# Softmax sums of a cross-attention kernel: across partitions on DVE, and the DVE queue in another order

## The chip, the core and the metric

The kernel runs on one core of a Trainium2 chip. Five engines work side by side: TensorE (PE, matmuls; its weight loads are listed as PEld), VectorE (DVE), ScalarE (ACT), GpSimd (POOL) and SyncE (SP), which here only issues the DMAs. Each takes its own instructions in order; semaphores join them. The metric is the device time of one execution in microseconds (us); lower is better.

## What is computed

A gated cross-attention of 8 batches, 56 queries and 1500 context rows, with 32 query heads over 8 key and value heads, and a gated feed-forward network behind it. The attention takes nearly all of the time:

```python
q = (query @ wq).reshape(b, tq, HQ, D)          # 8 x 56, 32 heads of 128
k = (key @ wk).reshape(b, tk, HKV, D)           # 8 x 1500, 8 heads of 128
v = (value @ wv).reshape(b, tk, HKV, D)
k = jnp.repeat(k, REP, axis=2)                  # REP = 4
v = jnp.repeat(v, REP, axis=2)
scores = jnp.einsum('bqhd,bkhd->bhqk', q * (1.0 / jnp.sqrt(D)), k)
probs = jax.nn.softmax(scores, axis=-1)
out = jnp.einsum('bhqk,bkhd->bqhd', probs, v).reshape(b, tq, HQ * D)
return out @ wo
```

## The kernel before

**Precision.** Every factor of a matmul is held as two parts, a rounded one (`_hi`) and the remainder (`_lo`), and a product takes three matmuls (lines 976 to 978: hi x hi, hi x lo, lo x hi). ACT makes the rounded part, DVE or GpSimd the remainder.

**Loops.** The 8 key and value heads are worked in two groups `g` of four. In a group, all 8 batches follow one another, and in each batch the four heads `p` = 0 to 3; so there are 64 steps `s`. A step has R = 224 columns (4 query heads x 56 queries). The 1500 context rows lie in 12 chunks of 125 partitions, and scores stand transposed: context rows on partitions, queries on columns. So the maximum and the sum of a softmax row go across partitions.

**One step on TensorE** (`body`, line 1097): the keys of the *next* step in three parts (`k_use`, 128 x 500 each, banks 6, 7, 6: the third part waits until DVE has made the remainder of the first, line 1012); in even steps the values of this step and the next in 12 chunks (`values`, 125 x 256, a ring of the four banks 2 to 5, so that the fifth chunk waits for the first remainder `v_lo`, line 1040); the scores of the next step (`scores`, banks 0 to 5); and the weighting of the values by this step's probabilities (`weigh`), which ends with two matmuls by a matrix of ones, rounded sums and their remainder (lines 1077 and 1078). They leave the row sums on all partitions beside the result.

**One step on DVE** (`body`, line 861): three `subtract` of the maximum from the scores, into SBUF, with the key remainders `k_lo_use` of the next step between and behind them; `row_sum` over the exponentials of each partition; in even steps the 12 value remainders `v_lo_use`; then `max_use` and `spread_max`: the maximum over chunks, 32 x 32 transposes, a reduce, four small copies that gather the quarters (line 813), four reduces, a broadcast copy and a transpose back (7 us in all); then `out_use`: the reciprocal of the sums (line 848) and the multiply of the weighted values (line 850).

**The others.** ACT: the rounded keys `k_hi_use`, exponentials `exp_use`, rounded probabilities `probs_hi`, rounded values `v_hi_use`, the rounded sums `sums_hi`, and `take_w`, which copies the weighted values and sums from bank 7 to SBUF (it waits for `weigh` and for `out_use` of the step before; the next keys' second part waits for it). GpSimd: the remainders of the probabilities (three a step), of the sums (`sums_lo`), of the queries, and in the third step of a batch the six remainders of the next batch's context. SP: the loads of context and weights, and at the change of group four `exchange`s, which store a quarter of the attention result and load queries in its place, each as soon as the multiply of its step in the last batch is done.

The last pair of steps has code of its own in each engine's `body` (`then == LAST`): two banks for the values, and the last maximum between their remainders.

## Time and profile before

| | before |
|---|---|
| median of 3 runs | 1988.09 us (1983.01 to 1997.3) |
| the profiled execution | 1987.27 us, of which the span from first to last instruction is 1985.5 us |
| granted TensorE clock, mean | 0.977 of full speed |
| PE, PEld busy | 1872.8 us (94%), 1707.7 us (86%) |
| DVE, ACT, POOL busy | 1313.1 us (66%), 883.9 us (45%), 829.1 us (42%) |

Matmuls overlap each other in the records, so PE's busy time says little; where TensorE stands still is read from idle times and from the starts of its matmuls. The loops over steps run from about 110 to 1775 us.

### The profile page before, as it was taken

Reading aid. Unit: us, or ns where it says so; the run is one execution under the profiler, and the core shown is the slowest. Engines: PE = TensorE matmul, PEld = TensorE weight load, DVE = VectorE, ACT = ScalarE, POOL = GpSimd, SP = SyncE. Lnnn points to the kernel's source line nnn. Section 1 sums busy time; section 2 is a strip of 40 time slices with the busy share of each in tenths; the row PEclk is TensorE's granted clock in tenths of the full one; section 3 lists DMA queues with packets and bytes.
Section 4 is the critical chain, followed back from the end, with each engine's and each line's share of the span. In section 5 each row is a group of like instructions: output and inputs, shape, how many; then the busy total and the mean of one; then the engine's idle time right before and its main releaser. Section 6 shows DMA issues by size and latency. Waiting matters only on the chain.

```text
span 1985.5 us, 32957 instructions
## 1 busy us (share of the span) xinstructions
PE 1872.8 (94%) x12692; PEld 1707.7 (86%) x12692; DVE 1313.1 (66%) x2038; ACT 883.9 (45%) x1372; POOL 829.1 (42%) x457
## 2 busy tenths in 40 slices
PE   7999999999999999998899999999999999998988
PEld 6888888888899988898888889988888888887765
DVE  2156777777777676765777777766776767774455
ACT  3435454444535454435444443545444545443232
POOL 3225353452525352526445252535253535434352
PEclk9999999999999999999999999999999999999989
DMA  4511001010101010104301010101010100103300
GB/s 164 203 42 31 32 21 41 2 60 0 62 0 62 0 62 0 52 1 147 117 6 58 0 62 0 62 0 62 0 62 0 29 33 21 43 1 114 121 32 19
DMA packets 21617, 90.45 MB, mean 46 GB/s; under 512 B 2938, under 2 KB 2938, under 8 KB 19012
## 3 DMA queue, kind: packets, MB, share of 16 engines
q1 hardware_dynamic: 21572, 89.83, 13.1%
q8 instruction: 31, 0.51, 0.1%
q14 instruction: 14, 0.11, 0.0%
HBM read 81.56 MB, written 8.26 MB: 45 GB/s over the span
## 4 chain that ended last, share of the span: by engine, by line
PE 47%; DVE 30%; issue 12%; ACT 8%; POOL 1%; DMA 1%; DVEq 1%; SPq 0%
PE banks L976 16%; PE banks L977 16%; PE banks L978 15%; DVE mx L801 10%; DVE w_sb L848 5%; ACT p_sb L593 4%; DVE p_sb L831 3%; DVE row_mx L817 2%; DVE all_mx L813 2%; DVE quad_mx L809 2%; ACT k_hi L567 2%; DVE turned L804 2%; DVE turned L822 1%; DVE k_lo L787 1%; DVE rs L837 1%
## 5 line engine op out<-in xcount | busy, mean ns | idle before, releaser
L461 POOL TENSOR_TENSOR pt<-p_sb,pt 125x896 fp32r<-125x896 f32 x192 | 417.3, 2174 | 430.1 <-ACT pt L598 430.1
L976 PE MATMUL banks<-wv_hi,cx_hi 128*125 128x256 f32 x1536 | 434.8, 283 | 8.1 <-DVE v_lo L793 8.1
L977 PE MATMUL banks<-wv_lo,cx_hi 128*125 128x256 f32 x1536 | 432.9, 282 | 0.0
L978 PE MATMUL banks<-wv_hi,cx_lo 128*125 128x256 f32 x1536 | 431.7, 281 | 0.0
L976 PE MATMUL banks<-cx_hi,wk_hi 128*128 128x500 f32 (+1 forms) x832 | 339.4, 408 | 72.5 <-DVE k_lo L787 72.5
L793 DVE TENSOR_TENSOR v_lo<-banks,v_hi 125x256 fp32r<-125x256 f32 x384 | 156.8, 422 | 273.9 <-ACT v_hi L573 273.3
L977 PE MATMUL banks<-cx_lo,wk_hi 128*128 128x500 f32 (+1 forms) x832 | 334.5, 402 | 0.0
L978 PE MATMUL banks<-cx_hi,wk_lo 128*128 128x500 f32 (+1 forms) x832 | 334.3, 402 | 0.0
L430 POOL TENSOR_TENSOR cx_lo<-stage,cx_hi 128x1000 fp32r<-128x1000 f32 (+2 forms) x105 | 267.6, 2567 | 87.7 <-ACT cx_hi L527 78.4
L976 PEld LDWEIGHTS banks<-wv_hi,cx_hi 128*125 128x125 f32 x1536 | 288.4, 188 | 11.3 <-DVE v_lo L793 9.2
L977 PEld LDWEIGHTS banks<-wv_lo,cx_hi 128*125 128x125 f32 x1536 | 287.6, 187 | 1.7
L978 PEld LDWEIGHTS banks<-wv_hi,cx_lo 128*125 128x125 f32 x1536 | 287.0, 187 | 0.0
L976 PEld LDWEIGHTS banks<-cx_hi,wk_hi 128*128 128x128 f32 (+1 forms) x832 | 160.8, 193 | 119.3 <-DVE k_lo L787 82.5
L454 POOL TENSOR_TENSOR qs_lo<-qo,qs_hi 128x224 fp32r<-128x224 f32 x64 | 42.8, 669 | 508.8 <-ACT qs_hi L581 508.8
L573 ACT ACTIVATE v_hi<-banks 125x256 fp32r<-125x256 f32 x384 | 145.6, 384 | 243.4 <-PE banks L978 237.2
L593 ACT ACTIVATE p_sb<-p_sb 125x896 f32<-125x896 f32 x192 | 182.3, 950 | 156.5 <-DVE p_sb L831 156.4
L976 PE MATMUL banks<-pt,v_hi 125*128 125x224 f32 (+2 forms) x856 | 243.9, 285 | 6.3 <-DVE v_lo L780 4.6
L978 PE MATMUL banks<-pt,v_lo 125*128 125x224 f32 (+2 forms) x856 | 244.0, 285 | 0.0
L977 PE MATMUL banks<-pt,v_hi 125*128 125x224 f32 (+2 forms) x856 | 243.1, 284 | 0.0
L801 DVE TENSOR_REDUCE mx<-banks 125x224 f32<-125x1792 f32 (+1 forms) x128 | 196.5, 1535 | 56.3 <-PE banks L978 56.3
L787 DVE TENSOR_TENSOR k_lo<-banks,k_hi 128x500 fp32r<-128x500 f32 x192 | 129.6, 675 | 142.3 <-ACT k_hi L567 142.3
L976 PE MATMUL banks<-qs_hi,k_hi 128*125 128x224 f32 x768 | 209.3, 272 | 0.0
(138 smaller groups left out, 3630.6 us busy)
## 6 DMA issues: line engine op xcount, KB each, us to landing
stage<-ctx SPq DMA_DIRECT2D x96, 500.0 KB, 4.5
stage<-wq SPq DMA_DIRECT2D x8, 1024.0 KB
stage<-wo SPq DMA_DIRECT2D x8, 1024.0 KB
q_dram<-qo SPq DMA_DIRECT2D x4, 896.0 KB, 7.1
o_dram<-qo SPq DMA_DIRECT2D x4, 896.0 KB, 3.5
qo<-q_dram SPq DMA_DIRECT2D x4, 896.0 KB, 4.7
qo<-o_dram SPq DMA_DIRECT2D x4, 896.0 KB, 6.6
stage<-wk SPq DMA_DIRECT2D x2, 1024.0 KB
```

What stands on the lines that cost most here:

```text
L430: nc.gpsimd.tensor_tensor(lo, staging(slot, rows, width), hi.bitcast(F32), ALU.subtract).then_inc(split_done, 1)
L461: nc.gpsimd.tensor_tensor(third_of(pt_lo, j), third(j), third_of(pt_hi, j).bitcast(F32), ALU.subtract).then_inc(p_lo_done, 1)
L573: nc.scalar.activation(vh[0:CH, c, :], banks[0:CH, ring[c % len(ring)], 0:VW], copy).then_inc(v_hi_done, 1)
L593: nc.scalar.activation(own, own, ACT.Exp).then_inc(exp_done, 1)
L787: nc.vector.tensor_tensor(k_lo[:, c], banks[:, K_BANKS[q], 0:KW], k_hi[:, c].bitcast(F32), ALU.subtract).then_inc(k_done, 1)
L793: nc.vector.tensor_tensor(vl[0:CH, c, :], banks[0:CH, ring[c % len(ring)], 0:VW], vh[0:CH, c, :].bitcast(F32), ALU.subtract).then_inc(v_do ...
L801: nc.vector.tensor_reduce(mx[0:CH, own], score[:, j0:j1, :, :].rearrange("p j c r -> p r j c"), AX.XY, ALU.max).then_inc(max_step, 1)
L831: nc.vector.tensor_tensor(third(j), score[:, j * BANKC:(j + 1) * BANKC, :, :], for_chunks, ALU.subtract).then_inc(sub_done, 1)
L848: nc.vector.reciprocal(rinv, src[:, R:2 * R]).then_inc(rinv_ready, 1)
L976: nc.tensor.matmul(dst, ah, bh, start=first, stop=False)
L977: nc.tensor.matmul(dst, ah, bl, start=False, stop=False)
L978: return nc.tensor.matmul(dst, al, bh, start=False, stop=last)
```

## The change

The sums of two steps, an odd one and the even one behind it, are kept side by side (`rs`, 448 columns). DVE adds them across partitions as it does for the maximum, in six pieces (`sums_turn`, `sums_quads`, `sums_gather`, `sums_rows`, `sums_invert`, `sums_spread`); one piece stands behind each of the value remainders 4 to 9. The result `rinv` holds the reciprocals on all partitions, and `out_use` only multiplies. The two matmuls by ones, ACT's `sums_hi` and GpSimd's `sums_lo` are gone, and `take_w` copies 224 columns instead of 448.

DVE's loop is rotated: it begins with the maximum. In the step behind an odd one (`softmax_long`), the first key remainder stands ahead of the three subtracts; in the other (`softmax_short`) the order is the old one. The multiply of an odd step stands behind the value remainders, since its sums are ready only then. In SP's queue the second exchange stands behind five loads of context. In the last pair, the sums are added alone, ahead of the last maximum and behind the last row sum.

```diff
@@ SP
                 exchange(0)
-                exchange(1)
                 for q in range(1, PARTS):
                     load_next(L_SWITCH + 1 + q, NF * PW, part(ctx[0], q))
+                exchange(1)
                 load_next(L_SWITCH + 1 + PARTS, W4, wv[1])
@@ ACT
-                nc.scalar.activation(w_sb[:, :], banks[:, W_BANK, 0:2 * R], copy).then_inc(w_taken, 1)
+                nc.scalar.activation(w_sb[:, :], banks[:, W_BANK, 0:R], copy).then_inc(w_taken, 1)
@@ DVE
+            def sums_turn(n, rows=2):
+                dve.wait_ge(sum_step, n * SUM_CHAIN + rows)
+                nc.vector.transpose(turned[:, :], rs[:, :]).then_inc(sum_step, 1)
+            def sums_quads(n, rows=2):
+                dve.wait_ge(sum_step, n * SUM_CHAIN + (rows + 1))
+                nc.vector.tensor_reduce(quad_rs[:, :], turned[:, :].rearrange("p (b n) -> p b n", n=32), AX.X,
+                                        ALU.add).then_inc(sum_step, 1)
+            def sums_gather(n, rows=2):
+                dve.wait_ge(sum_step, n * SUM_CHAIN + (rows + 2))
+                for q in range(QUADS):
+                    ins = nc.vector.tensor_copy(all_rs[0:32, q * 2 * RB:(q + 1) * 2 * RB],
+                                                quad_rs[q * 32:(q + 1) * 32, :])
+                ins.then_inc(sum_step, 1)
+            def sums_rows(n, rows=2):
+                dve.wait_ge(sum_step, n * SUM_CHAIN + (rows + 3))
+                for q in range(QUADS):
+                    ins = nc.vector.tensor_reduce(row_rs[q * 32:(q + 1) * 32, :],
+                                                  all_rs[0:32, :].rearrange("p (q b) -> p b q", q=QUADS), AX.X,
+                                                  ALU.add)
+                ins.then_inc(sum_step, 1)
+            def sums_invert(n, rows=2):
+                dve.wait_ge(sum_step, n * SUM_CHAIN + (rows + 4))
+                nc.vector.reciprocal(row_rs[:, :], row_rs[:, :]).then_inc(sum_step, 1)
+                dve.wait_ge(sum_step, n * SUM_CHAIN + (rows + 5))
+                nc.vector.tensor_copy(turned[:, :].rearrange("p (b n) -> p b n", n=32),
+                                      row_rs[:, :].unsqueeze(2).to_broadcast([128, 2 * RB, 32])).then_inc(sum_step, 1)
+            def sums_spread(n, rows=2):
+                dve.wait_ge(sum_step, n * SUM_CHAIN + (rows + 6))
+                nc.vector.transpose(rinv[:, :], turned[:, :]).then_inc(rinv_ready, 1)
...
-                nc.vector.reciprocal(rinv, src[:, R:2 * R]).then_inc(rinv_ready, 1)
-                dve.wait_ge(rinv_ready, s + 1)
+                dve.wait_ge(rinv_ready, n + 1)
...
+            def softmax_long(s):
+                k_lo_use(s + 1, 0)
+                for j in range(KUSES):
+                    subtract(s, j)
+                k_lo_use(s + 1, 1)
+                k_lo_use(s + 1, 2)
+                row_sum(s, 0)
+            def values(v):
+                between = {3: sums_turn, 4: sums_quads, 5: sums_gather, 6: sums_rows, 7: sums_invert, 8: sums_spread}
+                for c in range(NCH):
+                    v_lo_use(v, c)
+                    if c in between:
+                        between[c](v)
             def body(it, g, b, then):
                 for p in range(PAIRS):
                     s = it * PAIRS + p
+                    if p % 2 == 0:
+                        max_use(s + 1)
+                        spread_max(s + 1)
+                        out_use(s, b, p, it * 2 + p // 2)
+                        continue
+                    softmax_short(s)
+                    max_use(s + 1)
+                    spread_max(s + 1)
+                    softmax_long(s + 1)
+                    if then == LAST:
+                        break
+                    values(it * 2 + (p + 1) // 2)
+                    out_use(s, b, p, it * 2 + (p + 1) // 2)
...
+                for step in (sums_turn, sums_quads, sums_gather, sums_rows, sums_invert, sums_spread):
+                    step(v)
                 max_use(s)
+                out_use(s - 2, b, 1, v)
...
@@ TensorE, weigh
-                pe.wait_ge(rs_lo_done, s + 1)
-                nc.tensor.matmul(banks[:, bank, R:2 * R], ones_r[0:CH, :], rs_hi[0:CH, :], start=True, stop=False)
-                nc.tensor.matmul(banks[:, bank, R:2 * R], ones_r[0:CH, :], rs_lo[0:CH, :],
-                                 start=False, stop=True).then_inc(w_full, 1)
+                ins.then_inc(w_full, 1)
```

Two places of DVE's order show the move (the line numbers of the two kernels differ). The first is where an odd step ends and the even one begins, behind the maximum's last pieces. Before:

```order
L822 COPY turned<-row_mx 128x224
...
L824 STREAM_TRANSPOSE turned<-turned 128x224
...
L848 RECIPROCAL w_sb<-w_sb 128x224
...
L850 TENSOR_TENSOR qo<-w_sb 128x4x56
L831 TENSOR_TENSOR p_sb<-banks,turned 125x2x2x224
...
L787 TENSOR_TENSOR k_lo<-banks,k_hi 128x500
L831 TENSOR_TENSOR p_sb<-banks,turned 125x2x2x224 x2
```

And of the change, at the same place:

```order
L803 COPY turned<-row_mx 128x224
...
L805 STREAM_TRANSPOSE turned<-turned 128x224
...
L768 TENSOR_TENSOR k_lo<-banks,k_hi 128x500
L812 TENSOR_TENSOR p_sb<-banks,turned 125x2x2x224 x3
...
L768 TENSOR_TENSOR k_lo<-banks,k_hi 128x500
```

The reciprocal and the multiply have left this place, and the key remainder has moved ahead of the first subtract. The second place is the value stretch of an even step, here from its fourth remainder on, of the change (`v_lo` are the remainders; before, twelve of them stand there with nothing between, and the maximum behind them):

```order
L774 TENSOR_TENSOR v_lo<-banks,v_hi 125x256
...
L825 STREAM_TRANSPOSE turned<-rs 128x448
...
L830 TENSOR_REDUCE quad_rs<-turned 128x14
...
L837 COPY all_rs<-quad_rs 32x14 x4
...
L845 TENSOR_REDUCE row_rs<-all_rs 32x14 x4
...
L853 RECIPROCAL row_rs<-row_rs 128x14
...
L855 COPY turned<-row_rs 128x448
...
L861 STREAM_TRANSPOSE rinv<-turned 128x448
...
L872 TENSOR_TENSOR qo<-w_sb,rinv 128x4x56
```

Between each two of these from the fourth remainder to the tenth one remainder stands (the reciprocal and the broadcast share a place), and the multiply of the odd step closes the stretch.

## Rows read from the trace of the kernel before

**Rows 1.** Totals of waits, whole run: who waited <- for whom, us, times, longest.

```profile
PE banks L976 <- DVE k_lo L787: 72.5, 33, 3.6
```

**Rows 2.** TensorE's timeline: start us, us, engine, line, operation, [idle before <- releaser].

```profile
321.90 0.28 PE L1077 MATMUL banks<-rs_hi,ones_r 125*128 125x224 f32 x1
...
322.13 0.40 PE L976 MATMUL banks<-cx_hi,wk_hi 128*128 128x500 f32 x1
...
327.40 0.39 PE L978 MATMUL banks<-cx_hi,wk_lo 128*128 128x500 f32 x1
329.89 0.49 PE L976 MATMUL banks<-cx_hi,wk_hi 128*128 128x500 f32 x1 [2.10 <-DVE k_lo L787]
```

**Rows 3.** DVE's timeline around the same wait, and up to the next maximum.

```profile
316.18 2.95 DVE L837 TENSOR_REDUCE rs<-p_sb 125x224 f32<-125x2688 f32 x1 [0.16 <-ACT p_sb L593]
...
326.00 1.51 DVE L848 RECIPROCAL w_sb<-w_sb 128x224 f32<-128x224 f32 x1
...
328.16 1.09 DVE L831 TENSOR_TENSOR p_sb<-banks,turned 125x896 f32<-125x896 f32 x1
329.17 0.67 DVE L787 TENSOR_TENSOR k_lo<-banks,k_hi 128x500 fp32r<-128x500 f32 x1
...
338.42 1.17 DVE L793 TENSOR_TENSOR v_lo<-banks,v_hi 125x256 fp32r<-125x256 f32 x3
...
343.40 0.42 DVE L793 TENSOR_TENSOR v_lo<-banks,v_hi 125x256 fp32r<-125x256 f32 x1 [0.99 <-ACT v_hi L573]
...
354.07 2.02 DVE L801 TENSOR_REDUCE mx<-banks 125x224 f32<-125x1792 f32 x1 [1.77 <-PE banks L978]
```

**Rows 4.** ACT's timeline around the same wait.

```profile
325.09 0.59 ACT L567 ACTIVATE k_hi<-banks 128x500 fp32r<-128x500 f32 x1 [0.51 <-PE banks L978]
329.28 0.95 ACT L593 ACTIVATE p_sb<-p_sb 125x896 f32<-125x896 f32 x1 [3.60 <-DVE p_sb L831]
...
334.08 0.59 ACT L567 ACTIVATE k_hi<-banks 128x500 fp32r<-128x500 f32 x1 [0.40 <-PE banks L978]
```

**Rows 5.** Windows: us, busy (x) PE, PEld, DVE, ACT, POOL; clock, DMA, GB/s.

```profile
327.70:381.40 53.70, 51.60 (x365) 48.08 (x364) 37.77 (x60) 21.54 (x36) 15.73 (x10) 0.97 0.00 0
381.40:433.70 52.30, 50.15 (x365) 46.84 (x364) 37.58 (x62) 28.28 (x43) 29.75 (x16) 1.00 0.18 59
...
sum 1592.50, PE 1527.34 PEld 1423.99 DVE 1131.08 ACT 730.38 POOL 668.05; mean PE 763.67 PEld 712.00 DVE 565.54 ACT 365.19 POOL 334.02
```

**Rows 6.** Groups by line and shape: xcount | busy us, mean ns | idle.

```profile
L804 DVE STREAM_TRANSPOSE turned<-mx 128x224 f32<-128x224 f32 x128 | 52.7, 412 | 4.4
L813 DVE COPY all_mx<-quad_mx 32x7 f32<-32x7 f32 x256 | 51.9, 203 | 4.8
L817 DVE TENSOR_REDUCE row_mx<-all_mx 32x7 f32<-32x28 f32 x256 | 49.8, 194 | 8.2
...
L809 DVE TENSOR_REDUCE quad_mx<-turned 128x7 f32<-128x448 f32 x64 | 39.6, 620 | 2.2
...
L822 DVE COPY turned<-row_mx 128x224 f32<-128x224 f32 x64 | 24.7, 386 | 2.2
```

**Rows 7.** GpSimd's timeline in an even step ahead of a next batch.

```profile
392.88 11.80 POOL L430 TENSOR_TENSOR cx_lo<-stage,cx_hi 128x1000 fp32r<-128x1000 f32 x5
405.14 2.35 POOL L430 TENSOR_TENSOR cx_lo<-stage,cx_hi 128x1000 fp32r<-128x1000 f32 x1 [0.46 <-ACT cx_hi L527]
```

**Rows 8.** Timelines at the change of group: DVE's four copies, GpSimd's remainder.

```profile
946.51 4.59 DVE L813 COPY all_mx<-quad_mx 32x7 f32<-32x7 f32 x4
...
945.50 4.62 POOL L430 TENSOR_TENSOR wv_lo<-stage,wv_hi 128x2048 fp32r<-128x2048 f32 x1 [2.32 <-ACT wv_hi L527]
```

**Rows 9.** SP's timeline at the change of group.

```profile
938.58 0.33 SPq L330 DMA_DIRECT2D stage<-wv  x1
```

**Rows 10.** TensorE's timeline in and behind the last pair of steps.

```profile
1785.82 0.58 PE L976 MATMUL banks<-wv_hi,cx_hi 128*125 128x256 f32 x1 [2.51 <-DVE v_lo L793]
...
1828.89 0.74 PE L976 MATMUL banks<-cx_hi,wv_hi 128*112 128x512 f32 x1 [4.51 <-DVE wv_lo L858]
```

More of the change, by code:

```diff
@@ L47 @@
 CHAIN = 11
+SUM_CHAIN = 8
 LOWEST = -3.0e38
@@ L832, in subtract, with row_sum @@
                                         ALU.subtract).then_inc(sub_done, 1)
-            def row_sum(s):
+            def row_sum(s, p):
                 dve.wait_ge(exp_done, s * KUSES + KUSES)
-                nc.vector.tensor_reduce(rs[0:CH, :], p4[0:CH, :, :, :].rearrange("p j r c -> p r j c"), AX.XY,
-                                        ALU.add).then_inc(rs_ready, 1)
-            def out_use(s, b, p, bank=None):
+                own = slice(p % 2 * R, (p % 2 + 1) * R)
+                nc.vector.tensor_reduce(rs[0:CH, own], p4[0:CH, :, :, :].rearrange("p j r c -> p r j c"), AX.XY,
+                                        ALU.add).then_inc(sum_step, 1)
@@ L842, in out_use @@
+            def sums_spread(n, rows=2):
+                dve.wait_ge(sum_step, n * SUM_CHAIN + (rows + 6))
+                nc.vector.transpose(rinv[:, :], turned[:, :]).then_inc(rinv_ready, 1)
+            def out_use(s, b, p, n, bank=None):
                 if bank is None:
@@ L859, in split_out, with softmax_short @@
                                         ALU.subtract).then_inc(ot_ready, 1)
+            def softmax_long(s):
[5 more added lines that the diff above has]
+                row_sum(s, 0)
+            def softmax_short(s):
+                subtract(s, 0)
+                k_lo_use(s + 1, 0)
+                subtract(s, 1)
+                subtract(s, 2)
+                k_lo_use(s + 1, 1)
+                k_lo_use(s + 1, 2)
+                row_sum(s, 1)
+            def values(v):
[4 more added lines that the diff above has]
+                        between[c](v)
             def body(it, g, b, then):
@@ L863, in body @@
                     s = it * PAIRS + p
-                    subtract(s, 0)
-                    k_lo_use(s + 1, 0)
-                    subtract(s, 1)
-                    subtract(s, 2)
-                    k_lo_use(s + 1, 1)
-                    k_lo_use(s + 1, 2)
-                    row_sum(s)
-                    if p == 2 and then == LAST:
-                        break
-                    if p % 2 == 0:
-                        for c in range(NCH):
-                            v_lo_use(it * 2 + p // 2, c)
+                    if p % 2 == 0:
+                        max_use(s + 1)
[3 more added lines that the diff above has]
+                    softmax_short(s)
                     max_use(s + 1)
                     spread_max(s + 1)
-                    out_use(s, b, p)
+                    softmax_long(s + 1)
[3 more added lines that the diff above has]
+                    out_use(s, b, p, it * 2 + (p + 1) // 2)
                 if then != LAST:
@@ L890, in body @@
                 split_out(0)
[L891 to L895 removed]
+                out_use(s - 1, b, 2, v, W_BANK)
+                row_sum(s, 1)
+                for step in (sums_turn, sums_quads, sums_gather, sums_rows, sums_invert, sums_spread):
+                    step(v + 1, 1)
+                out_use(s, b, 3, v + 1, LAST_BANK)
             nc.vector.memset(mx[:, :], LOWEST).then_inc(max_cleared, 1)
+            nc.vector.memset(rs[:, :], 1.0).then_inc(rs_cleared, 1)
             for q in range(KUSES):
                 k_lo_use(0, q)
+            dve.wait_ge(rs_cleared, 1)
+            nc.vector.memset(rs[96:128, :], 0.0).then_inc(sum_step, 1)
             nc.vector.memset(rinv[:, 0:2], 0.0).then_inc(w_done, 1)
@@ L903, in _ @@
             spread_max(0)
+            softmax_long(0)
+            values(0)
             each_step(dve, body)
```

49 lines of the change are left out of this document (14 added, 35 removed).

## The prediction

> **What bounds the kernel now.** I read the totals of waits first. TensorE has one large item: 33 times, 72.5 us in all, a key matmul waits for DVE's key remainder `k_lo` [rows 1]. I then followed one such wait, engine by engine, through a pair of steps.
>
> TensorE's timeline [rows 2] shows the two sum matmuls from 321.90, the key projection of the next step from 322.13, its second third ending with the matmul of 327.40, and then nothing until 329.89. The last third writes the bank of the first, so it waits until `k_lo_use(0)` has read that bank. DVE's timeline [rows 3] says why this is late: from 316.18 to 326.00 it runs the row sum and the maximum of the scores across partitions, then 1.5 us of reciprocal with its multiply, then the first subtract, and only at 329.17 the remainder, though ACT had begun its half at 325.09 [rows 4]. With 33 waits on 32 pairs of steps it comes once a pair: in the even step, whose key projection stands right behind this maximum, and not in the odd one.
>
> The wait has a second price, shown by windows of one pair each [rows 5]: 53.70 us where the granted clock averages 0.97, that is where TensorE falls for a while from 2.4 to 1.2 GHz behind the wait, and 52.30 us where it stays at 1.00. So one fall costs 1.40 us. It does not follow every wait: 30 pairs (two windows of 15 whole pairs, 115.80 to 911.10 and 974.40 to 1771.60) take 1592.50 us, 53.08 each, 0.78 above 52.30, so about 17 of the 30 contain one.
>
> **The change, part by part.** The base is the profiled execution, 1987.27 us (its span is 1985.5), 0.8 us below the median of 1988.09.
>
> *Sum matmuls removed.* A pair holds TensorE from 321.90 to 322.13 [rows 2]; 64 steps at 0.23 make **14.7 us**. The ACT rounding and the GpSimd remainder of the sums go too. I count nothing for them: ACT waits for TensorE and GpSimd for ACT at those places; if that cover were gone they would be worth 0.4 and 0.7 us a step.
>
> *Reciprocal away, remainder in front.* Take as zero the start of the key projection after the change, 321.90. TensorE wants `k_lo(0)` two thirds later; a third is 12 matmuls at (327.40 - 322.13)/23 = 0.229, or 2.75 us, so at 5.5. DVE is through with the maximum at 326.00, or 4.1, and no reciprocal, multiply or subtract follows. It may be through up to 0.5 earlier, because the odd step before it loses its 1.5 us reciprocal too but is soon held by ACT's part of the third key third. ACT's part is done 0.23 earlier than now, at 3.6 [rows 4]. The remainder therefore starts between 3.6 and 4.1, lasts 0.67, and ends at 4.3 to 4.8, ahead of 5.5. All **72.5 us** go, and with them the falls of the clock behind them, 30 x 0.78 = **23.5 us**.
>
> *What is late next.* The three subtracts now stand behind the remainder and the values' chunks behind both. From the start of `k_lo(0)` to the end of the first value remainder: the remainder 0.67; first subtract to first exponential 1.12 (328.16 to 329.28); from there to ACT's third key copy 4.40 (to 334.08, less the 0.40 that it waited for TensorE, which now comes earlier); from there over the exponential and the row sum to the value remainder 4.34 (to 338.42); itself 0.39 [rows 3, 4]. That is 10.9, so it ends at 14.5 to 15.0. TensorE starts the values at 3 x 2.75 = 8.25, has four banks for them, and a chunk takes 1.41 (the remainders follow it, 0.42 busy and 0.99 idle [rows 3]), so it wants the first bank back at 13.9. A new wait of 0.6 to 1.1 us appears there. Successive DVE instructions overlap by up to 0.1 (328.16 + 1.09 against 329.17), which shortens it; no row excludes nothing at all. I take 0.75 for 31 even steps (the last has its own code): **23 us lost**. Whether the clock falls behind so short a wait, rows 5 don't show; bounds 0 and 1.40 each time, and I take 0, since behind a wait of 2.1 to 2.2 it fell only about every second time.
>
> *The sums on DVE.* None of the new instructions has a row; the maximum's are nearest [rows 6]. A transpose of twice the columns: 0.41 to 0.82, twice; the quad reduce reads the same shape, 0.62; the gather of 4 copies at 0.20, 0.8; 4 row reduces, 0.8 to 1.6; the reciprocal of 14 columns instead of 224 (1.51 us [rows 3]), under 0.2; the broadcast 0.4 to 0.8. In all 3.5 to 5.7, I take 4.3 for two steps. They stand in DVE's 0.99 us gaps between value remainders, one a gap, so they cost nothing there. Behind each one waits the next remainder, for which TensorE waits four chunks later: about 3.2 us of slack (four chunks, 5.7, less the 1.41 in which the chunk is made and some 1.1 for ACT's and DVE's parts). Without that cover a pair would cost 4.3 us, 133 in all.
>
> *The gather beside GpSimd.* This is the one price that I doubt. Once a batch, in the even step before the next batch, GpSimd makes context remainders without a pause, five in 11.80 us, 2.36 each, just while values are computed [rows 7]. The same sort of copy was once held by such an instruction: GpSimd worked from 945.50 to 950.12, and the four copies that began at 946.51 took 4.59 instead of 0.8 [rows 8]. So a copy waits at least for the instruction that is running. If the first two copies wait, the gather takes 2.4 to 4 us, close to the slack; bounds are 0 and four full instructions, 9.4 - 3.2 = 6.2 us of TensorE's time a batch. I take 0 and leave the rest to rivals. The Trainium skill ("SBUF — State Buffer", section "Who interferes with whom") says that a DVE copy in a two-port mode and a GpSimd instruction exclude each other for the whole instruction, the first one issued winning. The rows agree for one case; by that rule each of the four copies could lose in turn, which is the dearest rival below, at 2019 us.
>
> *Multiply of the odd step moved.* It now stands behind the value remainders, where DVE is idle 1.77 us before the next maximum [rows 3]: nothing, with 0.39 as the upper bound per pair. Nobody else waits for it earlier than ACT's next take of the weighted values, half a pair later.
>
> *SP's queue.* The second exchange now stands behind five context loads and ahead of the load of the value weights, issued at 938.58 [rows 9]. Its store waits for the multiply that moved behind the values. So the weights may come up to some 4 us later, once. But then GpSimd's long instruction of [rows 8] comes later too, and may miss the copies that it held. Nothing, plus or minus 4.
>
> *The end.* For the last pair the sums stand alone, and ahead of the last maximum, which stands ahead of the value remainder for which TensorE waits 2.51 us at 1785.82 [rows 10]. With the multiply it is 4.7 us more there, and perhaps one more fall of the clock, 1.4. At 1828.89 TensorE waits 4.51 behind the last division; a reciprocal of 1.5 us and the sum matmuls, 0.23, leave that path. Net 4.4; as TensorE also reaches the place a little earlier, I take **5 us lost**.
>
> Sum: -14.7 - 72.5 - 23.5 + 23 + 5 = -82.7, or **1905 us**.
>
> **The rivals.** (a) As above: 0.66, own range 1879 (no new wait) to 1930 (a new wait of 1.1, and a fall of the clock behind some). (b) The gather waits for two or three context remainders and TensorE pays 1 to 3 us in 15 batches: 15 to 45 more, 1920 to 1950, about 1935. For it speak the unbroken 11.80 us; against it, that only the part beyond the slack counts: 0.19. (c) All four copies wait for a whole instruction each: 6.2 + 1.4 of clock, 15 times, 114 us, **2019, slower than before**. It turns the sign from 82.7/15 = 5.5 us a batch. Against it, the stretch without a pause ends after five: the sixth remainder starts 0.46 us after the fifth [rows 7]: 0.06. (d) The new wait at the values is as long as the old, 2.2 us: 31 x 1.45 = 45 and the clock's 23.5 come back, 1973: 0.05. It needs 1.1 us that the timetable doesn't have. (e) The change doesn't do what it says: the remainder is still late because something else holds DVE, and only the matmuls go: 1973, 0.04. Against it, DVE is done at 4.1 with a need at 5.5.
>
> **How the numbers follow.** A measurement of this kernel tells about 1% from no change. (a) and (b) are faster by more: 0.85. (d) and (e) lie within 1%: 0.09. (c) is slower: 0.06. The range from 1874 to 1951 holds (a), with 5 us below for SP's queue and the end, and all of (b).
>
> **What would show it.** Right: no wait of TensorE for `k_lo` in the pairs; a wait of about 0.75 for the first `v_lo` in each even step; a pair of steps of about 52.30 - 2.2 - 2 x 0.23 + 0.75 = 50.4 us; a granted clock near 1.00 through the loops; value remainders still ready in time behind the sums. Wrong: the gather's copies above 2 us each and, behind them, TensorE waiting for the seventh value remainder in one step of each batch; or a wait at the first `v_lo` of 2 us and more with the clock at half behind it; or a maximum that ends later than 5 us into the projection.

## The result, and the profile after

The changed kernel takes 1906.84 us (median of 4 runs, 1906.16 to 1913.02), against 1989.84 for the kernel before on the same chip: a ratio of 0.959 (95% interval 0.955 to 0.963). The prediction was 1905, from 1874 to 1951. The profiled execution has 1906.5 us and a span of 1904.7, which is 80.8 less than before. By stage, from the start of one key projection on TensorE to that of another:

| stage | before | after | difference |
|---|---|---|---|
| up to the first pair of the loops | 110.20 | 111.86 | +1.66 |
| two loops of 15 pairs each | 1592.5 | 1509.09 | -83.4 |
| the pair at the change of group | 63.26 | 59.01 | -4.25 |
| the last pair and all behind it | 219.50 | 224.75 | +5.25 |

TensorE's totals of waits after the change (who waited <- for whom, us in all, times, longest) answer to [rows 1]:

```profile
PE banks L1031 <- DVE v_lo L774: 31.1, 37, 7.6
...
PE banks L1031 <- DVE wv_lo L880: 6.3, 1, 6.3
...
PE banks L1031 <- ACT w_sb L578: 3.6, 1, 3.6
PE banks L1031 <- DVE k_lo L768: 1.8, 2, 1.0
```

Of 72.5 us of waits for `k_lo`, 1.8 are left. In their place stands a short wait at the first `v_lo` of each even step: of the 31.1 us, 8.95 are in the last pair, 22.1 in the loops and around them. DVE's timeline of the changed kernel shows why; the key projection of this even step begins at 314.37:

```profile
317.56 0.41 DVE L805 STREAM_TRANSPOSE turned<-turned 128x224 f32<-128x224 f32 x1
317.94 0.68 DVE L768 TENSOR_TENSOR k_lo<-banks,k_hi 128x500 fp32r<-128x500 f32 x1
318.54 3.08 DVE L812 TENSOR_TENSOR p_sb<-banks,turned 125x896 f32<-125x896 f32 x3
...
328.30 1.41 DVE L774 TENSOR_TENSOR v_lo<-banks,v_hi 125x256 fp32r<-125x256 f32 x4
329.63 0.64 DVE L825 STREAM_TRANSPOSE turned<-rs 128x448 f32<-128x448 f32 x1
...
331.24 0.61 DVE L830 TENSOR_REDUCE quad_rs<-turned 128x14 f32<-128x448 f32 x1
...
332.66 0.68 DVE L837 COPY all_rs<-quad_rs 32x14 f32<-32x14 f32 x4
...
334.07 1.00 DVE L845 TENSOR_REDUCE row_rs<-all_rs 32x14 f32<-32x56 f32 x4
...
335.48 0.23 DVE L853 RECIPROCAL row_rs<-row_rs 128x14 f32<-128x14 f32 x1
335.74 0.40 DVE L855 COPY turned<-row_rs 128x448 f32<-128x448 f32 x1
...
341.14 0.38 DVE L872 TENSOR_TENSOR qo<-w_sb,rinv 128x224 f32 x1
342.99 2.02 DVE L782 TENSOR_REDUCE mx<-banks 125x224 f32<-125x1792 f32 x1 [1.48 <-PE banks L1033]
```

The key remainder ends 4.25 us into the projection (318.62), ahead of its need at 5.5. The first of the four value remainders that stand together, 0.42 long, ends at 14.35. The sums, with the last transpose 4.2 us in all, are through long before the next maximum, for which DVE still waits 1.48 us for TensorE. On TensorE's timeline the new wait is this row (in brackets the idle time before and who ended it):

```profile
328.77 0.38 PE L1031 MATMUL banks<-wv_hi,cx_hi 128*125 128x256 f32 x1 [0.36 <-DVE v_lo L774]
```

It is 0.36 here and 0.34 to 0.84 in all other even steps but the first, which has 1.38: over 31 steps 19.8 us, 0.64 on the mean. The windows of the two loops (columns as in [rows 5]) have a granted clock of 1.00, where a pair of before with a fall had 0.97 [rows 5]:

```profile
111.86:865.25 753.39, 743.87 (x5402) 697.23 (x5401) 594.32 (x1067) 351.28 (x556) 313.38 (x161) 1.00 0.10 32
924.26:1679.96 755.70, 743.87 (x5402) 697.33 (x5401) 598.01 (x1066) 343.33 (x552) 314.15 (x162) 1.00 0.10 34
```

**The gather beside GpSimd.** In the even step ahead of a next batch the four copies that gather the quarters are held: their record grows from 0.68 us to several, and ends only when instructions of GpSimd have ended. DVE's and GpSimd's timelines of the changed kernel show first a usual step of this sort, and in the last row the step of the two loops where it was worst:

```profile
182.61 3.45 DVE L837 COPY all_rs<-quad_rs 32x14 f32<-32x14 f32 x4
...
178.64 7.04 POOL L428 TENSOR_TENSOR cx_lo<-stage,cx_hi 128x1000 fp32r<-128x1000 f32 x3
186.06 2.36 POOL L428 TENSOR_TENSOR cx_lo<-stage,cx_hi 128x1000 fp32r<-128x1000 f32 x1 [0.39 <-ACT cx_hi L518]
...
1093.77 5.81 DVE L837 COPY all_rs<-quad_rs 32x14 f32<-32x14 f32 x4
```

With 3.45 us instead of 0.68 no wait of TensorE follows; with 5.81 it waits 1.46 at the seventh value remainder, and that pair takes 51.95 us instead of 50.2.

**The end.** These rows of TensorE answer to [rows 10]; behind them stand DVE's and GpSimd's rows ahead of the second wait:

```profile
1703.07 0.58 PE L1031 MATMUL banks<-wv_hi,cx_hi 128*125 128x256 f32 x1 [7.55 <-DVE v_lo L774]
...
1747.50 0.74 PE L1031 MATMUL banks<-cx_hi,wv_hi 128*112 128x512 f32 x1 [6.34 <-DVE wv_lo L880]
```

```profile
1730.70 7.76 DVE L837 COPY all_rs<-quad_rs 32x14 f32<-32x14 f32 x4
...
1739.83 4.22 DVE L855 COPY turned<-row_rs 128x448 f32<-128x448 f32 x1
...
1727.18 6.42 POOL L459 TENSOR_TENSOR pt<-p_sb,pt 125x896 fp32r<-125x896 f32 x3 [4.07 <-ACT pt L589]
1733.56 4.70 POOL L428 TENSOR_TENSOR cx_lo<-stage,cx_hi 128x2048 fp32r<-128x2048 f32 x1
1739.19 4.60 POOL L428 TENSOR_TENSOR cx_lo<-stage,cx_hi 128x2048 fp32r<-128x2048 f32 x1 [0.93 <-ACT cx_hi L518]
```

The first wait grew from 2.51 to 7.55. The second, behind the last division, grew from 4.51 to 6.34: the gather and the broadcast copy of the last sums took 12.0 us together instead of 1.1, beside three stretches of GpSimd.

**The change of group.** Rows of SP, ACT, DVE and GpSimd in the changed kernel:

```profile
894.26 0.33 SPq L383 DMA_DIRECT2D o_dram<-qo  x1
897.86 0.33 SPq L386 DMA_DIRECT2D qo<-q_dram  x1
898.23 0.43 SPq L329 DMA_DIRECT2D stage<-wv  x1
...
904.98 1.91 ACT L518 ACTIVATE wv_hi<-stage 128x2048 fp32r<-128x2048 f32 x1 [10.65 <-DMA stage<-wv]
...
907.17 4.60 DVE L872 TENSOR_TENSOR qo<-w_sb,rinv 128x224 f32<-128x224 f32 x1 [4.51 <-ACT w_sb L578]
...
906.97 4.55 POOL L428 TENSOR_TENSOR wv_lo<-stage,wv_hi 128x2048 fp32r<-128x2048 f32 x1 [8.21 <-ACT wv_hi L518]
```

The weights' load waits behind the exchange, ACT behind the weights, and TensorE 3.60 us behind ACT's `w_sb`. GpSimd's long remainder of [rows 8] no longer holds the maximum's copies; it holds the multiply instead, 4.60 us where it usually takes 0.38.

### The profile page after: what moved, and what is told of

It is laid out like the page before. It is cut to its first block, busy times and chain, and to the rows that moved or that the text cites. A ratio compares the mean times of both kernels' runs of the same rounds, so it can differ in the third digit from the quotient of the medians.

```text
span 1904.7 us, 33141 instructions
## 1 busy us (share of the span) xinstructions
PE 1835.3 (96%) x12564; PEld 1677.7 (88%) x12564; DVE 1393.9 (73%) x2405; ACT 846.8 (44%) x1308; POOL 786.9 (41%) x392
## 4 chain that ended last, share of the span: by engine, by line
PE 58%; DVE 16%; issue 13%; ACT 10%; DMA 2%; POOL 1%; DVEq 0%; SPq 0%; ACTq 0%
PE banks L1031 20%; PE banks L1033 19%; PE banks L1032 19%; ACT p_sb L584 6%; DVE mx L782 4%; ACT k_hi L558 3%; DVE p_sb L812 2%; DVE rs L819 1%; DVE all_mx L794 1%; DVE row_mx L798 1%; DVE quad_mx L790 1%; DVE v_lo L774 1%; DVE turned L785 1%; ACT pt L589 1%; DVE all_rs L837 1%
## 5 line engine op out<-in xcount | busy, mean ns | idle before, releaser
L1031 PE MATMUL banks<-cx_hi,wk_hi 128*128 128x500 f32 (+1 forms) x832 | 327.5, 394 | 5.4 <-ACT w_sb L578 3.6
L1032 PE MATMUL banks<-cx_lo,wk_hi 128*128 128x500 f32 (+1 forms) x832 | 325.4, 391 | 0.0
L1033 PE MATMUL banks<-cx_hi,wk_lo 128*128 128x500 f32 (+1 forms) x832 | 325.0, 391 | 0.0
L774 DVE TENSOR_TENSOR v_lo<-banks,v_hi 125x256 fp32r<-125x256 f32 x384 | 151.7, 419 | 103.6 <-ACT v_hi L564 101.3
L1032 PE MATMUL banks<-qs_lo,k_hi 128*125 128x224 f32 x768 | 208.8, 272 | 0.0
```

The source lines that it names most:

```text
L774: nc.vector.tensor_tensor(vl[0:CH, c, :], banks[0:CH, ring[c % len(ring)], 0:VW], vh[0:CH, c, :].bitcast(F32), ALU.subtract).then_inc(v_do ...
L1031: nc.tensor.matmul(dst, ah, bh, start=first, stop=False)
L1032: nc.tensor.matmul(dst, ah, bl, start=False, stop=False)
L1033: return nc.tensor.matmul(dst, al, bh, start=False, stop=last)
```

## The experiments

Each kernel was timed beside the kernel before; "loops" is the sum of the two loops of 15 pairs in its profile, "change" the pair at the change of group, "end" what follows the start of the last pair's key projection. The stretch behind TensorE's second wait of the end has the same code in all rows, and it took from 156.0 us (granted clock 0.93) to 165.0 (0.86), so where loops and medians differ, the loops tell more of an edit.

| kernel | median us | ratio to before (95%) | loops | change | end |
|---|---|---|---|---|---|
| before | 1989.84 | 1 | 1592.5 | 63.3 | 219.5 |
| the change | 1906.84 | 0.955 to 0.963 | 1509.1 | 59.0 | 224.8 |
| front_alone | 1982.19 | 0.995 to 0.997 | 1586.0 | 64.2 | 223.1 |
| multiply_moved_alone | 1937.43 | 0.973 to 0.977 | 1533.9 | 67.4 | 219.8 |
| matmuls_back | 1916.92 | 0.962 to 0.969 | 1516.4 | 61.3 | 224.9 |
| front_undone | 1908.99 | 0.956 to 0.962 | 1511.0 | 61.8 | 224.0 |
| gather_by_reduce | 1908.37 | 0.956 to 0.960 | 1507.1 | 62.6 | 231.3 |
| front_undone_by_reduce | 1891.49 | 0.949 to 0.952 | 1495.1 | 61.0 | 222.7 |
| last_pair_later | 1890.32 | 0.947 to 0.953 | 1493.7 | 60.8 | 220.7 |
| weights_first | 1867.44 | 0.937 to 0.940 | 1483.3 | 52.1 | 223.0 |
| weights_first_alone | 1911.30 | 0.959 to 0.963 | 1512.0 | 55.9 | 231.4 |
| max_by_reduce | 1907.33 | 0.958 to 0.961 | 1505.4 | 58.5 | 223.4 |
| front_in_best | 1886.94 | 0.945 to 0.951 | 1500.0 | 53.0 | 224.6 |
| sums_in_one_block | 1999.53 | 1.004 to 1.007 | 1593.7 | 66.6 | 224.7 |

**One part at a time, on the kernel before.** Only the key remainder in front, in even steps:

```diff
-                    subtract(s, 0)
-                    k_lo_use(s + 1, 0)
+                    if p % 2 == 0:
+                        k_lo_use(s + 1, 0)
+                        subtract(s, 0)
```

> The kernel before with one part of the change alone: in even steps the first key remainder stands ahead of the three subtracts; the reciprocal and the multiply stay in front of it. My theory: the wait for the key remainder falls from 2.1 to about 1.1 us a pair, and a new wait of about 1.7 us appears at the fifth value chunk, since the exponentials start later; the two together are longer than the old one by 0.6 us (20 us in all), and shorter waits make the clock fall less often (up to 23 us back): 1970 to 2010, no clear change. Rival: the place of the remainder is what gained; then 1.1 us and the falls of the clock go in each pair and the time is near 1930.

Measured 1982.19, 7.6 us less (ratio 0.996). TensorE's timeline of this kernel in one even step:

```profile
328.99 0.49 PE L980 MATMUL banks<-cx_hi,wk_hi 128*128 128x500 f32 x1 [1.09 <-DVE k_lo L787]
339.06 0.38 PE L980 MATMUL banks<-wv_hi,cx_hi 128*125 128x256 f32 x1 [1.41 <-DVE v_lo L793]
```

The old wait is halved and a longer one stands behind it: TensorE's waits for `k_lo` and `v_lo` are 93.1 us in all, against 81.5 before. The loops are 6.5 us shorter all the same, because their granted clock is 1.00 and not 0.98. So order at this place alone moves the wait and doesn't remove it; what it won was the clock, now that two waits of 1.09 and 1.41 us stand where one of 2.10 stood.

Only the odd step's reciprocal and multiply behind the value remainders (and the second exchange behind the context loads with them):

```diff
+                        max_use(s + 1)
+                        spread_max(s + 1)
+                        out_use(s, b, p)
+                        continue
+                    softmax(s)
...
+                    softmax(s + 1, True)
...
+                    for c in range(NCH):
+                        v_lo_use(it * 2 + (p + 1) // 2, c)
```

> The kernel before with another part alone: the division of the odd step (reciprocal of 224 columns and multiply, 1.9 us) moved behind the value remainders, as the change does with its multiply; sums stay on TensorE, the first key remainder stays behind the first subtract; the second exchange is moved behind five context loads as in the change. My theory: what gained is that 1.9 us of DVE work left the stretch ahead of the key remainder, whatever made the sums. The key remainder then ends at about 5.9 us into the key projection where 5.5 is wanted; 0 to 0.4 us of wait for it, about 0.4 us for the first value remainder, no falls of the clock: 60 to 80 us less than before, 1910 to 1930. Rival: the gain needs the sums off TensorE, ACT and GpSimd; then the time stays above 1965.

Measured 1937.43: this move alone, with the sums still on TensorE, brings 52 of the 83 us. Waits for `k_lo` fall to 24.0 us, and the loops' windows show a clock of 1.00. It missed its range by 7 us, and two places account for that. One is the change of group, where TensorE waits 6.4 us for `w_sb`. The other is shown by this pair of rows, of DVE and of GpSimd, in a step ahead of a next batch: the multiply is held, the maximum starts late, and TensorE waits 0.95 us for `k_lo` behind it, as in 14 such steps.

```profile
192.28 1.53 DVE L850 TENSOR_TENSOR qo<-w_sb 128x224 f32 x1 [0.16 <-DVE w_sb L848]
...
191.21 2.35 POOL L430 TENSOR_TENSOR cx_lo<-stage,cx_hi 128x1000 fp32r<-128x1000 f32 x1 [0.45 <-ACT cx_hi L527]
```

**The matmuls put back.** The change, with two matmuls of 224 columns more in each step:

```diff
+                nc.tensor.matmul(banks[:, bank, R:2 * R], vh[0:CH, c, i], pt_hi[0:CH, c, :], start=True, stop=False)
+                ins = nc.tensor.matmul(banks[:, bank, R:2 * R], vh[0:CH, c, i], pt_lo[0:CH, c, :], start=False, stop=True)
```

> The changed kernel with two matmuls of 224 columns put back at the end of each step's weighting (they repeat products of the last chunk into columns that nobody reads). This prices the removed sum matmuls alone. My theory: TensorE is the bound nearly everywhere now, so they cost 64 x 0.23 = 14.7 us, less what falls into the waits at the first value remainder (a later TensorE meets a remainder whose date hangs on the key projection behind the matmuls, so nothing falls in): 1917 to 1923. Rival: DVE and ACT set the pace of a pair, and the matmuls fall into waits: within 4 us of 1907.

Measured 10.1 us more, not 14.7. In the loops it is 7.3 where 60 steps at 0.23 would be 13.8: the waits for `v_lo` fall from 31.1 to 24.9 us in all, so part of the matmuls only fills time in which TensorE waited.

**The order undone, the sums left on DVE.** The first subtract ahead of the key remainder again:

```diff
+                subtract(s, 0)
                 k_lo_use(s + 1, 0)
-                for j in range(KUSES):
+                for j in range(1, KUSES):
```

> The changed kernel with one part undone: in the even step the first key remainder stands behind the first subtract again (with a wait of DVE that keeps this subtract behind GpSimd's last read; that read is long done). My theory: TensorE's waits follow from two dates, the first key remainder (wanted two thirds into the key projection) and the first value remainder (wanted after four value chunks). With the subtract in front, the key remainder comes 1.0 us later, which is just in time (no wait, or up to 0.2 us), and the first exponential, and with it the first value remainder, 0.6 us earlier, so that the wait there of about 0.6 us goes: 10 to 18 us less than the changed kernel, 1889 to 1897. Rival one, the remainder in front is what the gain hangs on: the old wait for it is back, 0.3 us and more a pair, 1910 to 1950. Rival two, order matters little and the gain is the work taken away: within 5 us of 1907.

Measured 1908.99, no difference, against an expected gain of 10 us and more. In pairs without a next batch the theory held: the wait at the first `v_lo` is gone and they take 49.37 us in the first loop and 49.9 in the second, where a wait of 0.23 for `k_lo` is left. But ten of the 14 others took 51.5, and the rows of DVE and GpSimd say why:

```profile
180.72 5.80 DVE L837 COPY all_rs<-quad_rs 32x14 f32<-32x14 f32 x4
...
176.75 7.07 POOL L428 TENSOR_TENSOR cx_lo<-stage,cx_hi 128x1000 fp32r<-128x1000 f32 x3
184.17 2.32 POOL L428 TENSOR_TENSOR cx_lo<-stage,cx_hi 128x1000 fp32r<-128x1000 f32 x1 [0.35 <-ACT cx_hi L518]
```

The gather, now a little earlier against GpSimd, lost to the instruction after the stretch as well, and TensorE waited 1.44 us at 187.03. That is rival (b) of the prediction. To tell it from other causes, the gather was written in a form that no trace shows held, a reduction over one element (and the broadcast in two halves of seven blocks), first with the change's order and then with the order undone:

```diff
-                    ins = nc.vector.tensor_copy(all_rs[0:32, q * 2 * RB:(q + 1) * 2 * RB],
-                                                quad_rs[q * 32:(q + 1) * 32, :])
+                    ins = nc.vector.tensor_reduce(all_rs[0:32, q * 2 * RB:(q + 1) * 2 * RB],
+                                                  quad_rs[q * 32:(q + 1) * 32, :].unsqueeze(2), AX.X, ALU.add)
```

> The changed kernel with the four gather copies of the sums written as reduces over one element (the maximum's reduces were never held by GpSimd in any trace), and the broadcast copy in two halves of 7 blocks (224 columns, the form that was never held) instead of one of 14. My theory: in the loops the held copies (3.1 us instead of 0.7 in one step a batch) hide in the slack of the value remainders, but for one wait of 1.5 us; behind the last pair they don't: gather and broadcast took 10.9 us more there and TensorE's last wait is 6.3 us instead of some 2.8. So the loops stay within 3 us and the end gains about 3.5: 1901 to 1905. Rival: the held copies cost in each batch (15 times 1 us and more): 1892 or less. Second rival: a reduce over one element is held as well: 1907.

> As before it (gather by reduces, broadcast in halves), and the first key remainder behind the first subtract in even steps, as in the run front_undone. That run had pairs of 49.4 us, and of 51.5 us where the gather met three GpSimd instructions instead of two and TensorE waited 1.4 us for a later value remainder. My theory: the 51.5 come from the gather alone; without it all pairs are 49.4 to 49.9, 0.5 to 0.8 us less than in the changed kernel (15 to 25 us over the loops), and the end gains 3.5: 1880 to 1889. Rival: the order itself makes the value remainders late in the step ahead of a next batch (ACT splits context there): pairs of 51.5 stay and the time is 1900 or more.

With the change's order the loops stay as they were (1507.1 us; the one pair of 51.95 is gone), so held copies of 3.45 us had cost nothing there. The last wait shrank to 4.82, not to the 2.8 that was expected, and the median stayed. These rows of gather_by_reduce, DVE's and then GpSimd's, show where the other 2 us went:

```profile
1741.52 0.39 DVE L874 TENSOR_TENSOR qo<-banks,rinv 128x224 f32<-128x224 f32 x1 [7.10 <-PE banks L1035]
1741.83 2.39 DVE L965 TENSOR_TENSOR a_lo<-a_raw,a_hi 128x16 fp32r<-128x16 f32 x1
...
1739.50 4.68 POOL L428 TENSOR_TENSOR cx_lo<-stage,cx_hi 128x2048 fp32r<-128x2048 f32 x1 [0.89 <-ACT cx_hi L518]
```

The sums are ready 7.10 us before TensorE is, so they have left this path. But `a_lo`, the remainder of a small factor of the feed-forward part, which stands behind the last multiply, is now held in their place: 2.39 us, where it took 0.17 in the changed kernel.

With the order undone the pairs of 51.5 are gone and the median is 1891.49, 17 less, of which the loops hold 12.0: with no gather held, the key remainder in front costs more than it brings. Without it the waits for `v_lo` fall from 29.3 to 10.9 us in all, and those for `k_lo` rise only from 1.8 to 4.7. The groups of these lines in weights_first, a later kernel with the same edits (count, then busy us, mean ns, idle):

```profile
L857 DVE COPY turned<-row_rs 128x224 f32<-128x224 f32 x66 | 22.4, 381 | 1.1
...
L838 DVE TENSOR_REDUCE all_rs<-quad_rs 32x14 f32<-32x14 f32 x132 | 20.3, 154 | 1.4
```

and in the changed kernel, where the waiting shows in the means:

```profile
L837 DVE COPY all_rs<-quad_rs 32x14 f32<-32x14 f32 x132 | 73.8, 559 | 1.4
...
L855 DVE COPY turned<-row_rs 128x448 f32<-128x448 f32 x33 | 20.3, 615 | 1.1
```

**Towards a better version.** On top of it, the last pair's sums and multiply stand behind the first division, out of the way of the last maximum:

```diff
-                for step in (sums_turn, sums_quads, sums_gather, sums_rows, sums_invert, sums_spread):
-                    step(v)
-                out_use(s - 2, b, 1, v)
...
+                for step in (sums_turn, sums_quads, sums_gather, sums_rows, sums_invert, sums_spread):
+                    step(v)
+                out_use(s - 2, b, 1, v)
```

> As front_undone_by_reduce, and in the last pair the sums and the multiply of the odd step stand behind the value remainders and DVE's first output remainder instead of ahead of the last maximum. My theory: the wait of TensorE in the last values, 2.5 us before and 7.3 to 7.6 in the changed kernel, is the 4.7 us of sums and multiply in front of the maximum; it goes back to 2.5 to 3.5 us, 4 to 5 us less than front_undone_by_reduce: 1876 to 1885. Rival: the maximum was late for another reason (ACT or the scores); then nothing changes.

The first wait of the end went from 7.5 to 2.52 us as expected, and the stretch from the last pair to the end of the second wait from 65.87 to 60.39. But the median is 1890.32, above its range: the stretch behind, whose code is the same, took 160.25 us for 156.80, at a granted clock of 0.89 for 0.91. Then the load of the value weights ahead of the second exchange, and the maximum's gather as reductions too:

```diff
+                load_next(L_SWITCH + 1 + PARTS, W4, wv[1])
                 exchange(1)
-                load_next(L_SWITCH + 1 + PARTS, W4, wv[1])
...
-                    ins = nc.vector.tensor_copy(all_mx[0:32, q * RB:(q + 1) * RB], quad_mx[q * 32:(q + 1) * 32, :])
+                    ins = nc.vector.tensor_reduce(all_mx[0:32, q * RB:(q + 1) * RB],
+                                                  quad_mx[q * 32:(q + 1) * 32, :].unsqueeze(2), AX.X, ALU.max)
```

> As last_pair_later, and at the change of group the load of the value weights stands ahead of the second exchange in SP's queue again, and the maximum's four gather copies are reduces too. My theory: in the changed kernel the exchange waits for the odd step's multiply behind the values, so the weights came 10.7 us late to ACT and TensorE waited 3.6 us for the copy of the weighted values behind them; that wait goes, and no copy of the maximum is held by GpSimd's long instruction that then comes early: 3 to 6 us less than last_pair_later, 1872 to 1880. Rival: the next queries, which the second exchange loads, become late instead: no gain.

Measured 1867.44, the best of all, and faster than both kernels. It is 22.9 below last_pair_later, where 3 to 6 were expected: the change of group gave 8.7, and the loops gave 10.4, for which the expectation had no term. Nearly every pair takes 49.33 us, where last_pair_later had 49.38 to 49.90 in most, and the pair at the change of group 52.1. Its window of the first loop:

```profile
111.03:853.69 742.66, 740.59 (x5402) 696.62 (x5401) 578.08 (x1082) 350.90 (x556) 313.64 (x161) 1.00 0.10 33
```

**Its edits alone, on the changed kernel**, and its order turned back:

> The kernel after the change with one edit: the load of the second group's value weights is issued ahead of exchange(1) on SP. Theory: the wait of 3.6 us for ACT's w_sb at the change of the group goes, the pair at the change of group falls from 59.0 to 53-56 us, all other pairs stay at 50.2: 1901 to 1904 us. Rival: the queries, now behind the weights, or a maximum's copy beside GpSimd come late instead, and nothing is won: 1906 to 1909.

> The kernel after the change with one edit: the four copies that gather the maximum are written as reductions over one element. Theory: the query remainder on GpSimd, about 0.4 us of which meets those copies on some steps, no longer delays the maximum, the waits of 0.64 to 0.75 us at the first value remainder shrink to 0.36, pairs of 50.2 become 49.9: 1899 to 1902 us. Rival: the maximum is not what makes that remainder late, and nothing changes: 1906 to 1908.

> weights_first (1867.44 us) with the key remainder in front again, as the change had it, and the DVE wait that its place behind the subtraction needed taken out. Theory: the wait for the first value remainder comes back, pairs 49.33 become about 49.9: 1878 to 1885 us. Rival: with no copy held by GpSimd the order makes no difference: 1865 to 1870.

The earlier load alone brought nothing that the median shows (1911.30). The wait for `w_sb` did go, but the weights' remainder then met the multiply in full, and TensorE waited 2.57 us for `k_lo` behind it; rows of DVE and GpSimd:

```profile
903.97 4.64 DVE L872 TENSOR_TENSOR qo<-w_sb,rinv 128x224 f32<-128x224 f32 x1
...
903.77 4.59 POOL L428 TENSOR_TENSOR wv_lo<-stage,wv_hi 128x2048 fp32r<-128x2048 f32 x1 [3.65 <-ACT wv_hi L518]
```

The pair at the change of group fell from 59.0 to 55.9, but three held gathers of 5.8 us in place of one took that back, and the end was 6.6 us longer in the profile. The maximum's reductions alone shortened the pairs from 50.2 to 49.93 as the theory had it, while three pairs of 51.66 with a held gather took some 5 us of that back; 3.7 us less in the loops is too little for these medians. Turning the order back in the best version cost 19.5 us, 16.7 of them in the loops (49.93 a pair), a little more than expected. So the price of the remainder in front has been measured twice, in the loops at 12.0 and 16.7 us.

**The cover taken away.** The change with its six pieces of the sums in one block behind the twelfth value remainder:

```diff
-                    if c in between:
-                        between[c](v)
+                for c in sorted(between):
+                    between[c](v)
```

> The kernel after the change with one edit: the six pieces of the sums stand in one block behind the twelfth value remainder of the odd step, not between the remainders. Theory: 4.3 us of work less about 1.5 us of idle time make the next maximum late by about 2.8 us, more than the 1.3 us of slack ahead of the key remainder, so 1.5 to 2.5 us of wait per pair, at the lower clock for part of them: 1952 to 1987 us. Rival: the next step has slack enough, and where the pieces stand makes no difference: within 5 us of 1907.

Measured 1999.53, which is 0.5% slower than before (ratio 1.004 to 1.007) and 93 us more than the change, 12 beyond the expected range. TensorE's rows in two odd steps, a pair apart:

```profile
575.89 0.49 PE L1031 MATMUL banks<-cx_hi,wk_hi 128*128 128x500 f32 x1 [1.41 <-DVE k_lo L768]
...
629.33 0.78 PE L1031 MATMUL banks<-cx_hi,wk_hi 128*128 128x500 f32 x1 [2.69 <-DVE k_lo L768]
```

The waits for `k_lo` are back, in the odd step now, 61.3 us in 33 times; they are longer where the gather meets GpSimd (2.21 us at 615.31), and the loops' clock is 0.99. The wait for `v_lo` stays beside them, 36.1 us. What the theory left out is the change of group, where TensorE then waits 10.95 us for `w_sb`. So the same instructions cost TensorE no wait of their own in the gaps between the remainders, but for held gathers, and 93 us behind them, 84.6 of these in the loops.

## Why the prediction came out, and where it missed

**The waits for `k_lo` and the clock** (-72.5 and -23.5). 70.7 us went, and no window of a loop shows a clock below 1.00. The remainder ended at 4.25, foreseen for 4.3 to 4.8. But the reason was only half named. The prediction counts on three things at once ("no reciprocal, multiply or subtract follows"). multiply_moved_alone (24.0 us of these waits left) and front_undone (5.6) show that the reciprocal and the multiply off DVE's path took the waits away, and that the remainder in front was not needed. That could be read from its own rows: maximum done at 4.1, a subtract of 1.09, a remainder of 0.67 and a need at 5.5 leave a remainder behind the subtract nearly in time.

**The new wait** (+23). 22.1 us of waits for `v_lo` outside the last pair, 19.8 of them at the place foreseen, so 0.64 for 0.75 in each of 31 steps: wanted at 14.04 (13.9 foreseen), there at 14.35 (14.5 to 15.0). Its clock was taken at nothing, and that held: behind waits of 0.3 to 1.46 us in the loops the granted clock did not fall. The runs add that front_undone_by_reduce is without this wait.

**The sum matmuls** (-14.7). Mis-sized as a gain by itself: putting them back costs 10.1 in the median, and 7.3 in the loops where the term has 13.8; the rest fills the new wait.

**The sums on DVE** (0). 4.2 us against 4.3 taken, hidden, and sums_in_one_block shows what the cover is worth. The slack of 3.2 was near: the gather of 5.81 was 5.13 too long and cost 1.46, so some 3.7 were there.

**The gather** (0, with rivals (b) and (c)). 3.45 us in the usual step, inside the 2.4 to 4 that was named; rival (b) came in one pair of the changed kernel, in three of weights_first_alone and of max_by_reduce, and in ten of front_undone, with a wait of about 1.45 us each. Rival (c) never came in a loop. That the changed kernel met the long hold only once in its loops was luck of its order, as front_undone shows: nothing in the prediction tells one time from ten.

**SP's queue and the odd multiply** (0 each). The weights came later, and the copies escaped, as the text has it, though not by "up to some 4 us": counted from the start of the maximum, ACT began the weights' rounding at 9.4 us instead of 1.6, and TensorE waited 3.60 us behind that. That the multiply would be held in their place, 4.60 us, was not foreseen; the bound of 0.39 for moving it was too low there. The Trainium skill ("SBUF — State Buffer", section "Who interferes with whom") states that a DVE instruction with two inputs in SBUF contends with a GpSimd instruction that reads it, and that a reduction does not. The rows agree on both: 4.60 and 1.53 us for the multiply and 2.39 for `a_lo`, 0.154 us for the reduction.

**The end** (+5) is the step that failed. "A reciprocal of 1.5 us and the sum matmuls, 0.23, leave that path" was to shorten the last wait by 1.7 us, and it grew by 1.83. The prediction had priced the hold only for the loops. Here GpSimd held the gather and the broadcast of the last sums, for 10.9 us together, and that is 3.8 more than the 7.10 us by which the sums were ready ahead of TensorE in gather_by_reduce; as `a_lo` then started too late to be held, the two runs differ by 1.5 (6.34 and 4.82). Where neither is held, the reciprocal has left the path as foreseen, but the hold of 2.39 us on `a_lo` takes back what that won: 4.82 less the 2.2 of this hold would be about 2.6, beside the 2.8 foreseen (an estimate from these rows; no run shows it).

The first wait grew by 5.04 where 4.7 were foreseen. That the stage still came to +5.25 is offset, not accuracy: a wait of 1.91 us for `k_lo` in the last pair of before (at 1773.54), which the sum counts under the 72.5, is gone in the same stage, and one of 1.32 at a value remainder (at 1793.00) shrank to 0.30. The clock weighs in it too: over the stage's first 35 us the granted clock is 0.85, where it was 0.95 before. The prediction has one fall of 1.4 us for this, and no run separates it from the waits.

So the total was met within 2 us partly by luck: one step had the wrong sign, the matmuls were sized too high for what they are worth now, and a part of the change (the remainder in front) was taken for a cure and was a cost.

## What to carry to other kernels

When a chain on an engine is late, first ask which instruction of it nobody needs yet: moving one reciprocal and multiply by half a step brought 52 us without any new arithmetic, and the reordering that looked like the cure cost 12 to 17 in the loops.

Small work can be free in the gaps that an engine has because another one sets its pace, as long as each piece stays within the gap and the slack behind it: here a gather of 3.45 us cost nothing, one of 5.81 cost TensorE 1.46, and all six pieces in one block cost 93 us.

How often the long hold came shifted with the order alone, from one pair in the changed kernel to ten in front_undone. So before two orders are compared, it is worth writing such copies in a form that these traces never show held. And when one held instruction is out of the way, look at the next on the path: `a_lo` took the place of the sums.

## What was not expected of the hardware

The broadcast copy of 14 blocks (448 columns) took 0.40 us where nothing ran beside it, as much as the one of 7 blocks and 224 columns (386 ns, [rows 6]), and in the changed kernel it was held by GpSimd, up to 4.22 us; in two halves of 7 blocks it took 381 ns each on the mean of 66. The reduction over one element did the work of such a gather copy in 0.154 us on the mean, and at the same pace beside GpSimd, as these rows of weights_first in a step ahead of a next batch show:

```profile
180.46 0.66 DVE L838 TENSOR_REDUCE all_rs<-quad_rs 32x14 f32<-32x14 f32 x4
...
176.51 7.05 POOL L428 TENSOR_TENSOR cx_lo<-stage,cx_hi 128x1000 fp32r<-128x1000 f32 x3
```

The time at the lower clock in the feed-forward part differs between executions of like code. These windows of the changed kernel and of weights_first_alone cover the same 295 matmuls, with nearly the same busy times of DVE, ACT and GpSimd, and differ by 6.3 us at a granted clock of 0.87 and 0.79:

```profile
1820.00:1904.70 84.70, 72.83 (x295) 46.76 (x293) 49.24 (x78) 25.73 (x45) 24.13 (x18) 0.87 0.07 21
```

```profile
1820.00:1911.00 91.00, 79.31 (x295) 51.33 (x293) 49.21 (x78) 25.81 (x45) 24.06 (x18) 0.79 0.06 20
```

What sets it there was not tried. It is as large as the edits of a few microseconds above, which is why those are read from the loops.
